# The second half's convolution placed between the third and the fourth spread on TensorE

## The diff under test

In each step TensorE's program puts `pointwise(u, 1)`, the convolution of the second half (in the image stage the 3 to 32 channel product), between the third and the fourth `spread`. It stood behind the fourth, and in steps with mixing behind the first two groups of mixing products as well. `inverse_y(u, 1)` stays where it was. No other engine's program changes.

```diff
@@ -626,15 +626,17 @@
             if u >= 2 and stage(u - 2)[0] == LAYERS:
                 third(u - 2, 3)
             if last:
-                for j in range(4):
+                for j in range(3):
                     spread(u - 1, j)
+            if now:
+                pointwise(u, 1)
+            if last:
+                spread(u - 1, 3)
             if m is not None:
                 mix(u, m, 0, 0)
                 mix(u, m, 0, 1)
-            if now:
-                pointwise(u, 1)
-                if stage(u)[0]:
-                    inverse_y(u, 1)
+            if now and stage(u)[0]:
+                inverse_y(u, 1)
             if m is not None:
                 mix(u, m, 1, 0)
                 mix(u, m, 1, 1)
```

## The program it belongs to

```python
h = layer_norm(x @ fc0_w + fc0_b, ln0_g, ln0_b)
h = jnp.transpose(h, (0, 3, 1, 2))
for i in range(LAYERS):                                   # 4
    w1 = w1r[i] + 1j * w1i[i]
    w2 = w2r[i] + 1j * w2i[i]
    x1 = spectral_conv(h, w1, w2)                         # rfft2, 2 x 12 x 12 modes, irfft2
    x2 = jnp.einsum('bchw,oc->bohw', h, conv_w[i]) + conv_b[i][None, :, None, None]
    h = x1 + x2
    h = jnp.transpose(h, (0, 2, 3, 1))
    h = layer_norm(h, ln_g[i], ln_b[i])
    if i < LAYERS - 1:
        h = gelu(h)
    h = jnp.transpose(h, (0, 3, 1, 2))
h = jnp.transpose(h, (0, 2, 3, 1))
h = gelu(h @ fc1_w + fc1_b)
h = gelu(h @ fc2_w + fc2_b)
h = h @ fc3_w + fc3_b
```

## Where the time went without the edit

| | |
|---|---|
| median of 3 runs | 5590.04 us (5585.1 to 5591.44) |
| profiled execution | time 5598.64 us, span 5596.9 us |
| mean granted TensorE clock | 0.819 |
| busy PE / DVE / ACT / POOL | 4437.2 / 3013.5 / 3200.4 / 576.2 us |
| PE ps L477 <- DVE h L701, whole run | 266.1 us, 320 times |
| PE ps L518 <- DVE hturn L733, whole run | 100.7 us, 150 times |

### One profiled run, no edit

How to read it: one execution, slowest core, us unless ns; L and a number is a source line. 1 busy time by engine, 2 the same in 40 slices (tenths; PEclk the granted TensorE clock), 3 DMA queues, 4 the chain that set the end, 5 groups by cost and what they waited for, 6 DMA issues and landing times. The chain is left out here.

```text
span 5596.9 us, 197095 instructions
## 1 busy us (share of the span) xinstructions
PE 4437.2 (79%) x92266; PEld 2064.1 (37%) x92266; DVE 3013.5 (54%) x2938; ACT 3200.4 (57%) x2536; POOL 576.2 (10%) x164
## 2 busy tenths in 40 slices
PE   6678687888888878888888788888878888856776
PEld 2334343322344443222444443222444433214555
DVE  6767766223666664225667663226666752235545
ACT  4445455777555556776555557775555567742322
POOL 1111111001111111001111110001111110000000
PEclk8778787998788888997888888997888889976655
DMA  2333323100233332001332332002233321002100
GB/s 47 106 118 108 107 81 104 54 9 13 80 88 109 83 99 77 23 5 23 109 89 81 109 89 62 11 7 71 84 91 108 82 73 42 3 15 85 30 26 15
DMA packets 372350, 366.17 MB, mean 65 GB/s; under 512 B 248942, under 2 KB 307694, under 8 KB 370158
## 3 DMA queue, kind: packets, MB, share of 16 engines
q1 hardware_dynamic: 371566, 353.94, 22.0%
HBM read 246.89 MB, written 106.95 MB: 63 GB/s over the span
## 5 line engine op out<-in xcount | busy, mean ns | idle before, releaser
L826 POOL TENSOR_TENSOR xsq<-h 128x2048 f32<-128x2048 f32 x160 | 576.0, 3600 | 4311.7 <-ACT h L838 4311.7
L838 ACT ACTIVATE h<-ps,cb 128x2048 f32<-128x2048 f32 x320 | 631.0, 1972 | 595.1 <-PE ps L457 541.3
L701 DVE TENSOR_TENSOR h<-ps,h 128x1024 f32<-128x1024 f32 x640 | 738.7, 1217 | 186.0 <-PE ps L477 186.0
L733 DVE STREAM_TRANSPOSE hturn<-h 128x2048 f32<-128x2048 f32 x256 | 590.5, 2307 | 373.5 <-issue 246.2
L850 ACT ACTIVATE h<-h,bet,gam 128x2048 f32<-128x2048 f32 x320 | 670.7, 2096 | 204.7 <-DVE h L701 204.7
L518 PE MATMUL ps<-hturn,dft_y 32*32 32x256 f32 x16384 | 626.9, 605 | 117.4 <-DVE hturn L733 100.7
L457 PEld LDWEIGHTS ps<-idft_y,zturn 28*64 28x64 f32 x32768 | 541.8, 193 | 382.7 <-issue 381.7
L457 PE MATMUL ps<-idft_y,zturn 28*64 28x64 f32 x32768 | 591.8, 293 | 75.8 <-issue 75.0
L592 PE MATMUL ps<-xsq,f 128*64 128x512 f32 x2048 | 506.9, 616 | 85.5 <-ACT hturn L889 55.8
L879 ACT ACTIVATE xsq<-ps,b 128x1024 f32<-128x1024 f32 x512 | 541.9, 1109 | 47.0 <-PE ps L580 46.5
L844 ACT ACTIVATE xsq<-h 128x2048 f32<-128x2048 f32 x160 | 306.9, 1918 | 352.9 <-PE ps L561 352.7
(11 more groups left out here) (152 smaller groups left out, 4153.6 us busy)
## 6 DMA issues: line engine op xcount, KB each, us to landing
mix_w<-scr_w SPq DMA_DIRECT2D x336, 384.0 KB, 4.8
scr_x<-xs SPq DMA_DIRECT2D x128, 288.0 KB, 3.6
xm<-scr_x SPq DMA_DIRECT2D x512, 72.0 KB, 2.2
scr_y<-ym SPq DMA_DIRECT2D x96, 384.0 KB, 6.3
yx<-scr_y SPq DMA_DIRECT2D x512, 72.0 KB
mix_w<-in_l_mix SPq DMA_DIRECT2D x48, 384.0 KB, 5.5
scr_w<-mix_w SPq DMA_DIRECT2D x48, 384.0 KB, 2.6
scr_p<-pos_s SPq DMA_DIRECT2D x8, 1024.0 KB, 3.9
```

What stands on the lines that cost most here:

```text
L701: v.tensor_tensor(hv, ps[:, 4 + 2 * (j % 2):6 + 2 * (j % 2), :], hv, ALU.mult).then_inc(z_done, 1)
L733: v.transpose(ht[:].rearrange("p a b c -> p (a b c)"), h[b][:, g, 2 * ip:2 * ip + 2].rearrange("p a w n -> p (a w n)")).then_inc(ht_done, 1)
L826: nc.gpsimd.tensor_tensor(sq, hv, hv, ALU.mult).then_inc(sq_half, 1)
L838: s.activation(h[b][:, g, :, w, :], ps[:, 0:4, :], ACT.Identity, bias=cb[:, k:k + 1]).then_inc(y_cp, 1)
```

## On the chip

New time over old: 1.0137, so slower.

| | before | after |
|---|---|---|
| median of 4 runs each | 5590.47 us (5585.1 to 5591.44) | 5665.03 us (5650.81 to 5683.85) |
| ratio, 95% interval | | 1.0137 (1.0106 to 1.0169) |
| profiled execution: time, span | 5598.64, 5596.9 us | 5659.89, 5658.1 us |
| mean granted TensorE clock | 0.819 | 0.808 |
| busy PE / DVE / ACT | 4437.2 / 3013.5 / 3200.4 us | 4435.7 / 3027.9 / 3191.2 us |

What follows compares the result with a forecast made beforehand. The prediction took VectorE's fourth scaling, not TensorE, to set the end of the relay's stretch in each step. It summed 5590 + 62 + 25 - 5 = 5672 us, range 5622 to 5712 us.

Steps and rivals of the forecast that it cites:

- Image stage, +62 us: 24 image-stage steps without mixing: fourth scaling, turn and forward transform each 2.6 us late behind a 3.69 us convolution, +62 us.
- Later layers, +25 us: 76 turning steps in later layers: about 36% at the low clock, each about 0.9 us late, +25 us.
- The strongest way to the other side: Convolution at full clock nearly everywhere: image stage 1 us late, later layers 0.5 us sooner, about 5570 us; faster: chance 0.05.
- Steps with mixing and at the full clock: Convolution also fills the wait ahead of mixing products; waits for turn or weights take most back, -5 us in all.

## Looking back

### Why the prediction was right, and which of its terms missed

**The main cause.** The fourth spread stands in one order with everything else on TensorE. Between the third and the fourth spread TensorE waited only 0.5 to 0.7 us for VectorE; the convolution put there takes 3.69 us in the image stage. The fourth scaling on VectorE, which had followed the third without a gap, then stands idle for 2.4 to 2.6 us in most of these steps, and the turn of h, the forward transform (3.54 us idle where it had 0.25 us), ScalarE's affine step and the copy behind it all follow late. With the move made in the image stage's steps without mixing alone (24, and the first of each pass) the kernel took 5663.37 us beside 5587.31 us, +76 us: as much as the whole change, +74.6 us. With only half of the convolution in front, the forward transform started 0.85 us later instead of 2.56 us, and the kernel was 29.5 us slower. Lateness follows the length of what is in front.

**Image stage, +62 us.** The forecast took the convolution's time less the filled wait and less the slack of the third scaling: 2.6 us in each of 24 steps. The traces differ by 61.8 us in them, 2.57 us each, and the forward transform starts 2.56 us later. Right in mechanism and size. In 19 of the 24 steps the convolution took 3.69 us, 18 of them at a granted clock of 0.50; before the change it took this long in 23. The Trainium skill ("TensorE: Matmul & The Clock Gate", Part 1, "What's actually happening") says that "the default state is throttled, and activity releases the throttle". By that rule the trace agrees: the convolution follows three spreads with waits between them and runs at 1.2 GHz, while the first half's, behind the transforms, takes 1.93 us at 2.4 GHz (granted clock 1.0).

**Later layers, +25 us.** The forecast had 36% of 76 turning steps late by 0.9 us, by the mean clock of the whole run. The traces differ by 25.8 us. The sum is right by luck, by two errors that cancel. The convolution ran at the low clock in more of these steps: in 59 of 76 before the change and in 41 after it, not in 27; the run's mean says little about this one place. And such a step costs less than 0.9 us: where the clock was low in both traces (36 steps) the forward transform started 0.76 us later and the step was 0.56 us longer. Part of the difference is that in the low-clock steps before the change the forward transform started 0.25 us after the turn's end on average, not 0.05 us, so TensorE came to it late by itself. At the full clock nothing is late, as forecast: the four scalings stay one block and what TensorE gains becomes a wait of 1.67 us for the turn.

**The strongest way to the other side, about 5570 us.** It wanted the convolution at the full clock nearly everywhere, and 0.5 us gained in each later step. The first did not come about in the image stage. In the later layers it did in 23 steps that were at the low clock before and not after, and they kept their length (-0.07 us each): the gain would not have come either. That way's 1 us late in the image stage was also set too high; with a convolution of 1.91 us, the wait of 0.53 us and a slack of 0.75 us (the third scaling's 1.15 less the spread's 0.40) it is an estimated 0.6 us.

**Steps with mixing and at the full clock, "-5 us in all".** This is the term that was mis-sized. The layer and head steps with mixing are 39.8 and 6.3 us shorter in the traces, less 7.7 us for the four of the image stage: -38 us, of which some 10 us may be that single trace before. With the move made in steps with mixing alone the kernel took 5552.55 us beside 5587.31 us, ratio 0.9934 (0.9912 to 0.9956). The forecast gave nearly all of it back to waits for the turn and for the weights. Only the second took a part: the wait for the weights rose from 3.8 to 30.0 us over the run, while the wait for the turn in the layer steps with mixing fell from 32 to 23 us. The turn, behind the copies of the mixed modes, starts 6.0 us after the fourth scaling in the step looked at, so a late scaling has room there. With the convolution ahead of the mixing products but behind all four spreads the kernel took 5556.56 us beside 5584.41 us, so this gain hardly needs the change's own place. Which part of the rearranged waits makes it 1.2 us a step or more is not settled.

**The head, not priced.** 23 steps without mixing cost 11.8 us: there the late fourth scaling holds up ScalarE's affine step and the copy behind it, and the variance waits for that copy (52.6 us over the run, 13.8 us before). The first steps of the passes add 3.3 us.

**The sum.** 62 + 25 - 5 = 82 us were forecast, 74.6 us measured in the medians, 61.8 + 25.8 - 38 + 12 + 3 = 64 us in the profiled executions, of which the one before was slower than its four runs and the one after the second fastest of four. With the moves made apart the kernel took +76, +37 and -35 us, which add up to +78. The direction and the size held since the largest term was right; the missed gain of the mixing steps was met in part by the missed loss of the head, which is luck.

The Trainium skill ("Perfetto Trace Analysis", "Optimization Strategies") sets as the goal "to keep the Matmul engine as high-utilization as possible" and, where it waits, to optimise the engines "blocking the critical path". This case shows how the two halves part: the wait ahead of the spreads fell by 104.4 us, but in the image stage VectorE's block of scalings was what the next work waited for, and filling TensorE's wait made it later.

### What to carry to other kernels

When an engine in a relay waits a short time for its partner, work may be put into that wait only up to the wait plus the partner's slack, here 0.5 + 0.5 us in the image stage; anything longer was paid in full there, by every consumer behind. Read the length of the moved work at the clock that it gets in that place, and by kind of step: the same move cost 2.6 us in one kind and gained 1.2 to 1.7 us in another, where the relay's last stage was not what the next work waited for. The better form here is the move in the steps with mixing alone, ratio 0.9934, or there the convolution ahead of the mixing products and behind all four spreads, 0.9955; their intervals overlap.

### What the runs showed of the hardware

In the image stage of the kernel with half of the convolution in front, two steps in a row with the same instructions differed by 2.4 us (20.94 and 23.32 us): in the second, TensorE's granted clock was 0.50 over the transforms and the variance, where it was 0.85 in the first. What TensorE did just before hardly differed: from the first spread to the forward transform it was busy for 5.5 of 8.2 us (granted clock 0.62) in the first step and for 5.6 of 8.3 us (0.57) in the second. Five of the 24 steps had the clock of 0.50 there, and they hold 14.9 of the 25.5 us that the steps lost; before the change none of the 24 had it. So a good part of this kernel's loss came with the clock, beside the lateness of 0.85 us a step. Why the clock stayed low in these five is not shown.
